# Attention stage of a transformer block: stacks turned by products, maxima between the weight loads, other steps for the output

**Trace summary.** One profiled execution on the slowest core, in us unless ns is written; L12 is line 12 of the kernel. 1 busy time (PEld: TensorE's weight loads), 2 busy tenths in 40 slices (PEclk: granted clock), 3 DMA queues, 4 the chain that ended last, 5 costly groups with the idle time before them and its releaser, 6 DMA issues.

```text
span 792.8 us, 13938 instructions
## 1 busy us (share of the span) xinstructions
PE 666.1 (84%) x5392; PEld 536.3 (68%) x5392; DVE 443.4 (56%) x1443; ACT 312.7 (39%) x607; POOL 186.7 (24%) x224
## 2 busy tenths in 40 slices
PE   2777599999999757878879787878666899999998
PEld 1223489999999535656656565656444688888887
DVE  7999745555554354583737373746443455545453
ACT  2121154444444324553535353525333244444442
POOL 7565320000000311312121222212100222222222
PEclk9999699999999867997979797979787799999999
DMA  5444100000000011120111111111110000000000
GB/s 172 117 131 138 53 1 1 1 2 1 1 1 1 14 20 32 35 62 13 41 32 39 35 39 35 40 34 33 37 54 2 0 8 7 7 8 7 7 1 14
DMA packets 20641, 25.36 MB, mean 32 GB/s; under 512 B 2528, under 2 KB 16224, under 8 KB 20320
## 3 DMA queue, kind: packets, MB, share of 16 engines
q1 hardware_dynamic: 20576, 24.47, 11.0%
HBM read 19.75 MB, written 1.05 MB: 26 GB/s over the span
## 4 chain that ended last, share of the span: by engine, by line
PE 65%; DVE 24%; DMA 5%; ACT 2%; issue 2%; POOL 1%; SPq 0%; DVEq 0%; ACTq 0%
PE ps L83 15%; PE ps L84 14%; PE ps L85 14%; PE ps L1081 6%; PE ps L1062 4%; DVE ps L1342 4%; PE ps L651 4%; DMA q_blocks<-max_t 4%; PE ps L1065 3%; PE ps L1042 3%; PE ps L1025 3%; DVE xn_then_rope L1365 3%; DVE w_lo L227 3%; DVE row_max L1339 3%; DVE mixed_t L377 2%; DVE z L369 2%
## 5 line engine op out<-in xcount | busy, mean ns | idle before, releaser
L83 PE MATMUL ps<-w_hi,xt_hi 128*128 128x352 f32 (+4 forms) x368 | 133.0, 361 | 3.1 <-DVE xt_lo L484 1.9
L84 PE MATMUL ps<-w_lo,xt_hi 128*128 128x352 f32 (+4 forms) x368 | 127.2, 346 | 0.0
L85 PE MATMUL ps<-w_hi,xt_lo 128*128 128x352 f32 (+4 forms) x368 | 127.1, 345 | 0.0
L1339 DVE TENSOR_REDUCE row_max<-ps 128x2 f32<-128x256 f32 x128 | 53.9, 421 | 123.5 <-PE ps L1042 123.5
L610 ACT ACTIVATE silu_gate<-ps 128x176 f32<-128x176 f32 (+1 forms) x168 | 56.5, 338 | 140.6 <-PE ps L85 140.3
L1263 ACT ACTIVATE probs<-ps 128x1024 f32<-128x1024 f32 x64 | 65.5, 1023 | 69.8 <-PE ps L1065 69.2
L83 PE MATMUL ps<-w_hi,hidden_t_hi 128*128 128x256 f32 (+1 forms) x272 | 81.9, 301 | 0.0
L83 PEld LDWEIGHTS ps<-w_hi,xt_hi 128*128 128x128 f32 x368 | 71.0, 193 | 10.9 <-DVE xt_lo L484 2.7
L84 PE MATMUL ps<-w_lo,hidden_t_hi 128*128 128x256 f32 (+1 forms) x272 | 76.2, 280 | 0.0
L85 PE MATMUL ps<-w_hi,hidden_t_lo 128*128 128x256 f32 (+1 forms) x272 | 76.2, 280 | 0.0
L85 PEld LDWEIGHTS ps<-w_hi,xt_lo 128*128 128x128 f32 x368 | 70.9, 193 | 6.0
(11 more groups left out here) (170 smaller groups left out, 1391.4 us busy)
## 6 DMA issues: line engine op xcount, KB each, us to landing
w_raw<-in_w_ffn SPq DMA_DIRECT2D x32, 404.0 KB, 3.4
q_blocks<-q_t SPq DMA_DIRECT2D x64, 48.0 KB
toeplitz<-in_toep SPq DMA_DIRECT2D x16, 128.0 KB, 2.0
residual<-in_x SPq DMA_DIRECT2D x2, 512.0 KB, 4.4
ctx_t<-in_ctx_t SPq DMA_DIRECT2D x1, 1024.0 KB, 7.0
wa_raw<-in_w_attn SPq DMA_DIRECT2D x1, 1024.0 KB, 4.8
out<-residual SPq DMA_DIRECT2D x8, 128.0 KB, 1.7
mask_q<-in_mask_q SPq DMA_DIRECT2D x8, 64.0 KB, 1.9
```

Source lines behind the costliest of these rows:

```text
L83: pe.matmul(out, hi, w_hi, start=first, stop=False)
L84: pe.matmul(out, hi, w_lo, start=False, stop=False)
L85: return pe.matmul(out, lo, w_hi, start=False, stop=last)
L1339: dve.tensor_reduce(MX[:, part, 1, at:at + 2, r], bank.rearrange("p (j w s) -> p j w s", j=2, w=2)[:, :, 1, :], AX_X, ALU.max)
```

**Timings so far.**

| what | value |
|---|---|
| median of 3 runs | 795.0 us |
| the profiled execution | 794.54 us, its span 792.8 us |
| mean granted TensorE clock | 0.905 |
| TensorE products busy | 666.1 us (84%) |
| VectorE busy | 443.4 us (56%) |
| ScalarE busy | 312.7 us (39%) |
| GpSimd busy | 186.7 us (24%) |

**Computes.**

```python
x = x + jnp.tanh(g_xattn[1]) * _L1_xattn_ref(_layernorm(x, axis=-1), mask, ctx, Wq, Wk, Wv, Wo, gate)

def _L1_xattn_ref(hidden_states, attention_mask, adapter, Wq, Wk, Wv, Wo, gate):
    q, k, v = (split_heads(hidden_states @ W, q_len) for W in (Wq, Wk, Wv))
    q = q * cos + _rotate_half(q) * sin
    k = k * cos + _rotate_half(k) * sin
    scores = jnp.einsum('bhqd,bhkd->bhqk', q, k) * inv_sqrt_d + attention_mask
    w = jax.nn.softmax(jnp.maximum(scores, lowest), axis=-1)
    attn_output = jnp.einsum('bhqk,bhkd->bhqd', w, v)
    a_k, a_v = split_heads(adapter @ Wk, adapter_len), split_heads(adapter @ Wv, adapter_len)
    a_scores = jnp.einsum('bhqd,bhkd->bhqk', q, a_k) * inv_sqrt_d
    a_scores = jnp.tanh(gate) * jax.nn.softmax(a_scores, axis=-1)
    attn_output = attn_output + jnp.einsum('bhqk,bhkd->bhqd', a_scores, a_v)
    return attn_output.transpose(0, 2, 1, 3).reshape(bsz, q_len, hid) @ Wo
```

**Modification.** Six things are changed, all in the attention. The stacks are turned by a product with the identity in a rounded 32-bit type instead of a transpose in plain float32, and for that the three writers of the remainders round to that type. On the queue the order for a sequence becomes: first weight load, second half's maxima, masks, second weight load. The turn of the input fills its bank ahead of the two output projections, which move from inner step 3 to 4. The output arithmetic of VectorE is laid over inner steps 0, 1 and 2 (before: 0, 1, 1), its rest moves from 2 to 3, the copy on ScalarE from 2 to 3. The residual moves from inner step 3 to 4. The adapter keys' remainder moves from 6 to 5.

```diff
--- before.py
+++ after.py
@@ -825,9 +825,13 @@
                     if 0 < b + 1 < NSEQ:
                         order += [(cls.FKT1, b + 1), (cls.FAT1, b + 1)]
                     if b > 0:
-                        order += [(cls.FM1, b), (cls.FO0, b - 1), (cls.FO1, b - 1)]
+                        order += [(cls.FM1, b)]
                     if b + 2 < NSEQ:
-                        order += [(f, b + 2) for f in front[:4]]
+                        order += [(cls.FX, b + 2)]
+                    if b > 0:
+                        order += [(cls.FO0, b - 1), (cls.FO1, b - 1)]
+                    if b + 2 < NSEQ:
+                        order += [(f, b + 2) for f in front[1:4]]
                     if b + 1 < NSEQ:
                         order += [(cls.FM0, b + 1)]
                     if b + 2 < NSEQ:
@@ -928,17 +932,19 @@
                 for part in range(2):
                     self.maxima_blocks_sync(sp, FIRST, part)
 
+                def weights(b, slot):
+                    sp.wait_ge(later_lo, 1 + 2 * b + slot)
+                    sp.dma_start(w_raw[:, self.next_weights(b, slot)], w_ffn1[2 * b + slot]).then_inc(in_raw[slot], 16)
+
                 def body(b, par, front, blocks):
+                    weights(b, 0)
+                    if b > 0:
+                        self.maxima_blocks_sync(sp, b, 1)
                     if front:
                         sp.wait_ge(self.sqread, 2 + 16 * (b + 1))
                         sp.wait_ge(self.mask_lo, b + 1)
                         self.masks_sync(sp, b + 2, par)
-                    for slot in range(2):
-                        sp.wait_ge(later_lo, 1 + 2 * b + slot)
-                        sp.dma_start(w_raw[:, self.next_weights(b, slot)], w_ffn1[2 * b + slot]
-                                     ).then_inc(in_raw[slot], 16)
-                    if b > 0:
-                        self.maxima_blocks_sync(sp, b, 1)
+                    weights(b, 1)
                     if blocks:
                         self.query_blocks_sync(sp, b + 1, 1 - par, 0)
                         self.maxima_blocks_sync(sp, b + 1, 0)
@@ -1022,8 +1028,9 @@
                     bank = self.fill_ready(pe, f, b)
                     for q in range(4):
                         g = g0 + q
-                        mm = pe.transpose(bank[:, q * P:(q + 1) * P],
-                                          stack[:, 4 * g:4 * g + 4, :].rearrange("p h d -> p (h d)"), ident[:])
+                        mm = pe.matmul(bank[:, q * P:(q + 1) * P],
+                                       stack[:, 4 * g:4 * g + 4, :].rearrange("p h d -> p (h d)").bitcast(F32R),
+                                       ident_r[:], start=True, stop=True)
                     mm.then_inc(self.mdone, 1)
 
             def sq_tensor(self, pe, b, par, m):
@@ -1131,10 +1138,10 @@
                             self.turn_tensor(pe, b + 1, [self.FAT1 if g else self.FKT1])
                         if g == 1 and out:
                             self.max_tensor(pe, b, 1)
-                        if g == 3 and out:
-                            self.project_out_tensor(pe, b - 1)
                         if g == 3 and front:
                             self.turn_x_tensor(pe, b + 2)
+                        if g == 4 and out:
+                            self.project_out_tensor(pe, b - 1)
                         if g == 4 and front:
                             self.project_qk_tensor(pe, b + 2)
                             self.project_v_tensor(pe, b + 2)
@@ -1268,7 +1275,7 @@
                             self.turn_scalar(act, b + 1, 1 - par, [self.FAT1 if g else self.FKT1])
                         if g == 1 and out:
                             self.max_scalar(act, b, 1)
-                        if g == 2 and out:
+                        if g == 3 and out:
                             self.turned_out_scalar(act, b - 1)
                         if g in (3, 5):
                             slot = int(g == 5)
@@ -1314,7 +1321,7 @@
             def adapter_keys_vector(self, dve, b):
                 dve.wait_ge(self.akh, 3 * b + 3)
                 bank = self.filled(dve, self.FA, b)
-                dve.tensor_tensor(AS[:, :, 8:16], bank[:, 0:C].rearrange("p (h d) -> p h d", d=HD), AS[:, :, 0:8],
+                dve.tensor_tensor(AS[:, :, 8:16].bitcast(F32R), bank[:, 0:C].rearrange("p (h d) -> p h d", d=HD), AS[:, :, 0:8],
                                   ALU.subtract).then_inc(self.read(self.FA, b), 1)
 
             def rope_vector(self, dve, b):
@@ -1414,25 +1421,22 @@
                         if maxima:
                             for k in (2 * m, 2 * m + 1):
                                 self.sq_vector(dve, b + 1, 1 - par, k)
-                        if m == 0 and out:
-                            self.out_vector(dve, b - 1, 0)
-                        if m == 1 and out:
-                            self.out_vector(dve, b - 1, 1)
-                            self.out_vector(dve, b - 1, 2)
-                        if m == 2 and out:
-                            self.out_rest_vector(dve, b - 1)
+                        if m < 3 and out:
+                            self.out_vector(dve, b - 1, m)
                         if m == 2 and front:
                             dve.wait_ge(self.qkl, 2 * b + 4)
                             self.norm.scale(dve, b + 2)
                         if m == 3 and maxima:
                             self.max_vector(dve, b + 1, 0)
                         if m == 3 and out:
-                            self.residual_vector(dve, b - 1)
+                            self.out_rest_vector(dve, b - 1)
                         if m == 3 and front:
                             self.x_vector(dve, b + 2)
+                        if m == 4 and out:
+                            self.residual_vector(dve, b - 1)
                         if m == 4 and front:
                             self.rope_vector(dve, b + 2)
-                        if m == 6 and front:
+                        if m == 5 and front:
                             self.adapter_keys_vector(dve, b + 2)
                     if maxima:
                         self.max_vector(dve, b + 1, 1)
@@ -1490,9 +1494,9 @@
             def stack_gpsimd(self, pool, b):
 
                 pool.wait_ge(self.qkh, 4 * b + 2)
-                pool.tensor_tensor(QS[:, :, 16:24], T1[:, 0], QS[:, :, 0:8], ALU.subtract).then_inc(self.qkl, 1)
+                pool.tensor_tensor(QS[:, :, 16:24].bitcast(F32R), T1[:, 0], QS[:, :, 0:8], ALU.subtract).then_inc(self.qkl, 1)
                 pool.wait_ge(self.qkh, 4 * b + 4)
-                pool.tensor_tensor(KS[:, :, 8:16], T1[:, 1], KS[:, :, 0:8], ALU.subtract).then_inc(self.qkl, 1)
+                pool.tensor_tensor(KS[:, :, 8:16].bitcast(F32R), T1[:, 1], KS[:, :, 0:8], ALU.subtract).then_inc(self.qkl, 1)
 
             def gpsimd(self, pool):
                 self.norm.gpsimd(pool, FIRST)
```

**Effect.** New time over old: 0.9266, so faster.

The kernel after takes 735.73 us (median of 4 runs, 734.77 to 736.81) against 794.35 us (4 runs); the ratio is 0.9266, with an interval of 0.9242 to 0.929. The profiled execution took 735.71 us, its span is 733.9 us, the mean granted clock 0.946.

The account below looks back on a forecast made before the run. TensorE was taken to set the attention's pace while standing still for other engines. The terms 20.4 + 13.6 + 6 - 6 + 6 = 40 us came off 795, giving 755 us, range 737 to 777.

Parts of the forecast that it names:

- the clock's term: Attention stage: fewer TensorE standstills should return about 1 us a step, 6 us in all; granted clock read as 0.85.
- The maxima's transfer: DMA queue in attention: issued between the two weight loads it goes out 8 us earlier, taking off 20.4 us of waits.
- The adapter keys: Ahead of the query turns: made one step earlier, they meet their data in time, taking off 13.6 us.
- Bank reads: TensorE's waits for VectorE's reading of score banks: reciprocals spread over three steps take off 6 of 17.0 us.
- The residual's wait: TensorE's 5.2 us wait does not go; it moves from the input turn to the next projection.
- The input turn: In attention, it now follows the output arithmetic closely; charged 1 us a step, 6 us in all.
- the prediction's way to the other side: Step 4: output product waits for VectorE's rest, projections for residual, clock stays low; near 799 us; same 0.05, slower 0.06.
- The turns, priced at nothing: Attention stacks turned by one-pass products: the prediction gave this change no gain or cost.

**Why the prediction was right in its direction and wrong in its size.**

**The main cause.** The kernel became 58.6 us faster (794.35 to 735.73 us) because TensorE, which sets the pace of the attention, no longer stands still for two things: the transfer of the second half's row maxima, which lay behind a weight load on the DMA queue, and the adapter keys, which VectorE made one inner step too late. With the queue's order alone changed the kernel took 758.97 us (34.1 us less), with the keys moved as well 738.67 us (another 20.3). Of each gain a part is the wait itself (about 26.5 and 14.5 us) and the rest the clock behind it.

**The step that failed: the clock's term.** The prediction read a mean clock of 0.85 in a window over one attention step and credited 1 us a step, 6 us in all, for a higher clock. By difference it was 18.6 us: 58.6 us gained, less 40.0 us by which the waits of TensorE had shrunk (83.6 to 43.6 us). TensorE's busy time in the attention says the same: 250.3 us before and 230.2 us after for the same products, at a clock of 0.83 and then 0.93. That the clock alone can give this was shown by filling the standstills of the kernel before with products that nobody reads: their time stayed taken up (in place of 51.0 us of waits there were 214 products of 0.24 us each), the attention's clock rose from 0.83 to 0.97, and the kernel still took 25.3 us less (767.83 against 793.09 us). A mean over a window hid what was to be seen one level down. The inner step after the maxima's wait (an inner step is an eighth of an attention step) lasted 7.28 us at a clock of 0.61, and 4.80 us at 1.00 when that wait was filled: 2.5 us, and 2.4 to 2.7 us in all five full attention steps, at this one place, where 1 us for the whole step had been credited.

For such a stretch the Trainium skill, TensorE: Matmul & The Clock Gate, HAM oscillation — how this bites in real kernels, takes as the penalty half of the time spent at the half level. A clock of 0.61 over 7.28 us means about 5.7 us at half level (0.39 x 7.28 x 2), a penalty of 2.8 us as an estimate by that page; the measured 2.5 us agrees roughly.

**The maxima's transfer: right in mechanism, sized too small.** The prediction said that the transfer, issued between the two weight loads, would go out 8 us earlier and that its wait would vanish; with the queue's order alone changed, no such wait is left. The size was 26.3 us in 7 waits, not 20.4 in 6, because the view that was read ended at 590 us and the seventh and longest came at 592.82:

```profile
592.82 0.80 PE L1062 MATMUL ps<-mask_hi,ident_r 128*128 128x512 f32 x1 [5.97 <-DMA q_blocks<-max_t]
```

**The adapter keys: right.** VectorE makes them one inner step earlier, and 13.6 us of TensorE's waits were expected to go; they fell from 13.6 to 0.5 us.

**Bank reads and new waits: right in kind.** Of 17.0 us for VectorE's reading of the score banks 6 were to go, as the reciprocals were spread over three inner steps; 9.0 went, which no run isolates from the other moves of the output. The residual's wait moved to the projection as said, and fell from 5.2 to 3.6 us. The input turn was charged 6 us; it waits 5.9 us more for the normalized input (8.6 against 2.7 us), but the output projection also waits 4.6 us more for its rest (11.1 against 6.5), which had no term in the sum. It stood in the prediction's way to the other side, with the residual some 6 us more in each of six steps; it came to 0.8 us a step, and the residual's wait did not grow. (That way's own terms, 36 us of waits and the lost 6 us of clock on top of 755, make 797 us and not 799.) Gains and charges of the output's moves cancel in the waits (42.6 us without, 43.8 with), yet these moves, with the stacks still turned by transposes, brought 5.5 us (738.67 to 733.19), at a clock of 0.94 instead of 0.89. That it was the clock is the difference of two profiles and not isolated by a run of its own.

**The turns, priced at nothing.** The stacks of query, key and adapter key are now turned by one-pass products with the identity instead of float32 transposes. In the kernel with all moves the price of nothing is near enough: 733.19 us with transposes, 735.39 and 735.73 us with products. The intervals of the two ratios to the kernel before just meet, but all eight times with products lie above all five with transposes, and the traces show a slower first attention step (clock 0.54 and 0.55 against 0.79 from 298 to 318 us), so a cost of about 2 us is likely. But this is no fixed price of the turns. Put alone into the kernel before, they cost 23.6 us (817.66 against 794.09 us) with nearly unchanged waits (82.4 against 83.6 us), because the clock after the remaining standstills stayed low longer (0.76 against 0.83 over the attention). With the moves that took the standstills away, most of this cost is gone too.

So the 755 us of the sum become 735.7: 12.6 us from the clock (18.6, not 6), 5.9 us from the wait that the window cut off, and 0.7 us because the kernel before took 794.35 and not 795.0 us. That the rest comes to almost nothing is luck: the bank reads gave 3.0 us more than counted and the residual 1.6, and the output's rest took 4.6.

**What to carry to other kernels.**

Where TensorE sets the pace, price a standstill at its length and at what the products after it lose: read the granted clock of the stretch right behind the wait (0.61 here), and not the mean of a whole step (0.85). If the wait can't be removed, products that nobody reads, laid into it, show what the clock alone is worth (25 us here) and can even be kept. Let a view of waits run to the end of the stage: here the last step of the pipeline had the longest one (5.97 us).

**What was not expected of the hardware.**

Four turns took 0.66 us at the full clock whether made by float32 transposes or by one-pass products, so the form of the product seemed free. But behind a standstill of the same 2.19 us, with nothing changed in the kernel before but the form of the turns and the rounding that it needs, the turns 4.8 to 5.0 us later were fast again in all six steps with transposes, and with products in none; there even the turns 11.0 to 12.6 us later were still slow in three of the six, though TensorE had been busy throughout. The same shows without that wait in the first attention step, from 298 to 318 us: a clock of 0.76 to 0.83 in the five kernels with transposes, 0.54 to 0.57 in the three profiles with products. The Trainium skill, TensorE: Matmul & The Clock Gate, Part 4: PE-mode transpose, says that a product in transpose mode does not count as busy in the same way for the clock; in these traces the clock came back sooner with transposes than without, and the measurement decides. What in the products makes the difference wasn't isolated: the turns are a small part of the work there (24 of them in an attention step of 41 us), and their placing against the standstills shifted along with the clock. The times of the kernel before with products for its turns also spread more (812.48 to 823.45 us) than those of any other kernel here.
